# An RWKV-style layer: xn is added to the decay's mix by an accumulating DMA, the decay's first projection has one pass, and the orders of all engines are new

## The chip, the cores and the metric

One Trainium2 chip, one of its cores. The metric is the device time of one execution in microseconds (us). The kernel is written in Bass: each engine has its own instruction stream, and semaphores are the only order between them.

## The reference

One block of a recurrent layer on x of 64 sequences, 64 tokens, 256 features, float32 throughout; 32 heads of 8. Cut to what matters:

```python
xn = _ln(x, ln1_w, ln1_b)
sx = _token_shift(xn, state[:, i1])                 # previous token minus this one
xxx = tanh((xn + sx * maa_x) @ maa_w1)              # 5 groups of 32
xxx = matmul(xxx, maa_w2)                           # 5 groups of 256
x5 = xn[:, :, None] + sx[:, :, None] * (maa_stack + xxx)
w = exp(-exp(time_decay + tanh(x5[:, :, 1] @ decay_w1) @ decay_w2))
r, k, v = x5[:, :, 3] @ Wr.T, x5[:, :, 0] @ Wk.T, x5[:, :, 2] @ Wv.T
g = silu(x5[:, :, 4] @ Wg.T)
def step(s, rkvw):                                  # per head, s is 8 x 8
    a = k_t[:, :, :, None] * v_t[:, :, None, :]
    out = einsum('bhk,bhkd->bhd', r_t, u * a + s)
    return (a + w_t[:, :, :, None] * s, out)
att = groupnorm(outs) * gn_w + gn_b
x = x + att * g @ Wo.T
xn2 = _ln(x, ln2_w, ln2_b); sx2 = _token_shift(xn2, state[:, i0])
rr = sigmoid((xn2 + sx2 * ffn_maa_r) @ ffn_Wr.T)
kk = square(relu((xn2 + sx2 * ffn_maa_k) @ ffn_Wk.T))
x = x + rr * (kk @ ffn_Wv.T)
```

## The kernel before, in words

The 64 sequences are cut into nine chunks of 4, 6, 8, 8, 8, 8, 8, 8 and 6 (SEQS). Features lie on partitions in two halves, tokens along the free dimension, up to 512 per chunk. Each chunk goes through the same stages, and several chunks are in work at once. What an engine does, and in which order, is a list written out by hand: DVE_ORDER, PE_ORDER, ACT_ORDER, POOL_ORDER and SP_ORDER hold pairs of a stage and a lag. Pass i of an engine's loop runs through its list, and stage s with lag k works on chunk i - k. So a stage at the end of a list with lag k, and the same stage at its start with lag k + 1, are the same place. No engine looks for ready work: each waits at the next stage of its list.

The stages, by the names used below. On TensorE: T1 transposes the normalized x; W1 is maa_w1; X01, X2, X3, X4 are the products by maa_w2 (X01 for mixes 0 and 1, X2 and X3 the two halves of mixes 2 and 3, which share the PSUM tile pb, X4 for mix 4); P0, P1, P3, P4 the projections by Wv, Wk, Wr, Wg; D1 and D2 the decay's two projections; CB and BO the bonus (u); S0 to S3 the sums over k of the four units of the recurrence; VR the group norm's variance; WO the product by Wo; T2 transposes for the second norm; RR, KK, Y2 the feed-forward products. On VectorE: shift makes sx and W1's input; mix0 to mix4 make sx * (maa + xxx), where mix2 stands for the first halves of mixes 2 and 3 and mix3 for the second ones (a_mix_pair, L414); a0 to a3 are the products k * v of the four units, sc0 to sc3 their scans along the tokens (L464, four each), rs0 to rs3 their products with r; gate, res, shift2 and out belong to the second half of the layer. The mixes are in the order v, k, w, r, g: mix 2 is the decay's. They are kept in x5, which has four slots: mix n lies in slot n mod 4.

Two buffers hold the units' state (kv, unit q in buffer q mod 2), so a2 must wait for S0 and a3 for S1. S0 to S3 add up in patt on top of BO. GpSimd puts the initial state into kv (s00 to s03), takes the norms' powers (rd1, rd2), and issues accumulating DMAs: ad1, ad3, ad4 add xn to slots of x5 from the third chunk on (FILL = 2), ay adds the feed-forward part to the stored output. SyncE moves v through DRAM (vst), loads it back, repeated over partitions, in two halves (vl0, vl1, tile vrep), loads x (lx, lr) and stores the first residual (sx2). vl0 waits for v's store and for a2 of the chunk before, vl1 for a3 of it; lr waits for the store by sx2 of the chunk before.

xn is added to mixes 0, 1, 3 and 4, by VectorE (add_xn, L392 to L398) or by DMA; to the decay's mix it is not: D1 (L832) makes the projection of xn (L842) and the projection of slot 2 (L846) into the same PSUM tile, waiting only until mix3 is made:

```python
pe.wait_ge(mixed, 5 * c + 4)
pe.wait_ge(k_ready, c + 1)
```

The functions that the diff touches, and what calls them:

Of the kernel before, what the change touches and what calls it, by code (L numbers as in the profile page):

```python
# [12 lines left out]
LORA, DECAY = 32, 64  # L13
# [5 lines left out]
FOLD, DFOLD = P // LORA, P // DECAY  # L19
HF = E // P  # L20
# [11 lines left out]
NQ = JH * HF  # L32


DVE_ORDER = [("rs1", 3), ("shift2", 4), ("mix4", 2), ("sc2", 3), ("a3", 3), ("rs2", 3), ("sc3", 3), ("rs3", 3),
             ("rk", 2), ("out", 4), ("a0", 2), ("shift", 1), ("bonus", 2), ("sc0", 2), ("gate", 3), ("rs0", 2),
             ("mix0", 1), ("mix1", 1), ("res", 3), ("a1", 2), ("a2", 2), ("mix2", 1), ("sc1", 2), ("mix3", 1)]
PE_ORDER = [("X01", 1), ("BO", 2), ("WO", 3), ("S0", 2), ("P0", 1), ("X2", 1), ("X3", 1), ("T2", 3), ("P1", 1),
            ("X4", 1), ("S1", 2), ("RR", 3), ("D1", 1), ("KK", 3), ("D2", 1), ("P3", 1), ("S2", 2), ("Y2", 3),
            ("T1", 0), ("S3", 2), ("CB", 1), ("VR", 2), ("P4", 1), ("W1", 0)]  # L40
ACT_ORDER = [("w", 2), ("r", 2), ("xn", 1), ("sq", 3), ("rstd", 3), ("tg", 2), ("th", 1), ("st", 0),
             ("st2", 3), ("v", 1), ("nrm2", 3), ("xn2", 3), ("k", 1), ("rr", 3), ("thd", 1), ("nrm", 0),
             ("kk", 3)]
POOL_ORDER = [("s02", 3), ("s03", 3), ("ad4", 2), ("s00", 2), ("ad0", 1), ("s01", 2), ("ad1", 1), ("rd1", 0),
              ("ay", 4), ("rd2", 3), ("ad3", 1)]
SP_ORDER = [("vl1", 4), ("vst", 3), ("lx", 1), ("vl0", 3), ("sx2", 5), ("lr", 4)]
LAGS = 5
ADDED = (0, 1, 3, 4)
MIXED = {0: 1, 1: 2, 3: 4, 4: 5}
FILL = 2  # L50
BY_DMA = (1, 3, 4)

VECS = ["ln1_w", "ln1_b", "ln2_w", "ln2_b", "maa_x", "maa0", "maa1", "maa2", "maa3", "maa4",
        "time_decay", "u", "gn_w", "gn_b", "ffn_k", "ffn_r"]
# [12 lines left out]
def build(nc, x, prev, s0, vecs, w1, w2, dw1, dw2, large, consts, out):  # L67

    vscr = nc.dram_tensor("v_scratch", [2, E * T], F32, kind="Internal").ap()
    with ExitStack() as ctx:  # L70
# [12 lines left out]
        dw1_sb = sb("dw1_sb", [P, HF, DECAY])  # L83
# [15 lines left out]
        rs1 = sb("rs1", [P, TT])  # L99
        sh1 = sb("sh1", [P, TT])  # L100
        xhat = sb("xhat", [P, TT, E])
        xn = sb("xn", [P, 2, HF, T])
        sx = sb("sx", [P, HF, T])
        mix = sb("mix", [P, HF, T])
        th = sb("th", [P, 2, T])
        x5 = sb("x5", [P, 4, HF, T])
# [4 lines left out]
        thd = sb("thd", [P, T // DFOLD])  # L111
        sg = sb("sg", [P, 2, JH, T])
        bonus = sb("bonus", [P, 2, JH, T])
# [5 lines left out]
        sq = sb("sq", [P, JH, T])  # L119
        rstd = sb("rstd", [P, T])  # L120
# [3 lines left out]
        rs2 = sb("rs2", [P, TT])  # L124
        sh2 = sb("sh2", [P, TT])
        xn2 = sb("xn2", [P, HF, T])
# [6 lines left out]
        pa = ctx.enter_context(nc.psum_tensor("pa", [P, 2, T], F32))  # L133
# [14 lines left out]
        mixed, rk_ready, bonus_ready, sg_ready = [sem(n) for n in ("mixed", "rk_ready", "bonus_ready", "sg_ready")]  # L148
# [16 lines left out]
        rk, kk_buf, xhat2, sx2, e_buf = th, sq, ob, sq, mix  # L165
# [15 lines left out]
        def x5_slot(n):  # L181
            return n % 4
# [5 lines left out]
        def wait_x5(engine, c, n):  # L188

            if dma_adds(c, n):  # L190
                engine.wait_ge(x5_added[n], 16 * (c + 1 - FILL))
            else:
                engine.wait_ge(x5_ready[n], min(c + 1, FILL) if n in BY_DMA else c + 1)

# [148 lines left out]
        def _(dve):  # L343
# [48 lines left out]
            def add_xn(c, n):  # L392

                nt = extent(c)[1]
                if not dma_adds(c, n):
                    dve.wait_ge(mixed, 5 * c + MIXED[n])
                    dst = x5[:, x5_slot(n), :, 0:nt]
                    dve.tensor_tensor(dst, dst, xn[:, c % 2, :, 0:nt], ALU.add).then_inc(x5_ready[n], 1)  # L398
# [15 lines left out]
            def a_mix_pair(c, p, a):  # L414

                dve.wait_ge(x_done, 4 * c + 2 + a)
                if a == 0 and c >= 1:

                    dve.wait_ge(d1_done, c)
                    dve.wait_ge(pr_done, c)  # L420
                mix_half(c, 2, a, pb[:, 0])
                mix_half(c, 3, a, pb[:, 1]).then_inc(mixed, 1)
                if a == HF - 1:
                    add_xn(c, 3)

            def a_rk(c, p):
# [107 lines left out]
            for i in range(NCH + LAGS):  # L534
                for name, lag in DVE_ORDER:
                    if 0 <= i - lag < NCH:
# [3 lines left out]
        def _(act):  # L540
# [47 lines left out]
            def a_xn(c, p):  # L588
                act.wait_ge(t1_done, c + 1)
                if c >= 2:  # L590

                    for n in ADDED:
                        wait_x5(act, c - 2, n)
# [141 lines left out]
        def _(pe):  # L735
# [94 lines left out]
                project(c, pa, lambda a: weight(name, a), x5[:, x5_slot(n)], done)  # L830

            def d1(c, p):  # L832
                pe.wait_ge(mixed, 5 * c + 4)
                pe.wait_ge(k_ready, c + 1)
                if c == 0:
                    pe.wait_ge(in_dw, 32)
                n = extent(c)[1]
                nf = n // DFOLD

                for a in range(HF):  # L840
                    for f in range(DFOLD):
                        pe.matmul(pa[f * DECAY:(f + 1) * DECAY, 0, 0:nf], dw1_sb[:, a, :],  # L842
                                  xn[:, p, a, f * nf:(f + 1) * nf], start=(a == 0), stop=False)
                for a in range(HF):
                    for f in range(DFOLD):
                        ins = pe.matmul(pa[f * DECAY:(f + 1) * DECAY, 0, 0:nf], dw1_sb[:, a, :],  # L846
                                        x5[:, x5_slot(2), a, f * nf:(f + 1) * nf], start=False, stop=(a == HF - 1))
                ins.then_inc(d1_done, 1)

            def d2(c, p):  # L850
# [145 lines left out]
```

## Time and profile before

| | us |
| --- | --- |
| median of 2 runs | 561.39 (561.1 to 561.69) |
| the profiled execution's own time | 561.0 |
| its span, first to last instruction | 559.1 |
| VectorE busy | 475.6 |
| TensorE busy (matmul) | 461.4 |
| ScalarE busy | 287.6 |
| GpSimd busy | 89.5 |

Times of instructions below come from the one profiled execution. PE is TensorE (its matmuls; PEld its weight loads), DVE VectorE, ACT ScalarE, POOL GpSimd, SP SyncE. A releaser after an arrow is the instruction whose end let a waiting one go. The granted clock is TensorE's: 1.00 is 2.4 GHz, 0.50 is 1.2 GHz.

### The profile page before, as it was taken

The page shows a single profiled execution, that of the slowest core. Times are in us where ns is not written, and L with a number is a line of the kernel's source. Part 1 is how long each engine was busy: PE and PEld are TensorE (multiplying, and loading weights), DVE is VectorE, ACT ScalarE, POOL GpSimd, SP SyncE. Part 2 cuts the span into 40 slices and gives each one's busy share as a digit, 9 for nine tenths or more (in the row PEclk, how much of TensorE's full clock was granted, in tenths as well). Part 3 has the DMA queues.
Part 4 walks back from the last instruction along what each step waited for, and adds up shares of the span by engine and source line. Part 5 has one row for each costly group of instructions (what it writes and reads, how often), then busy time and mean ns, then how long its engine had stood idle before and what let it go on. Part 6 is the DMA issues. An engine that isn't in the chain of part 4 may idle for free.

```text
span 559.1 us, 5698 instructions
## 1 busy us (share of the span) xinstructions
PE 461.4 (83%) x1952; PEld 257.7 (46%) x1952; DVE 475.6 (85%) x492; ACT 287.6 (51%) x623; POOL 89.5 (16%) x91
## 2 busy tenths in 40 slices
PE   0776988999899979998999989997999698557444
PEld 0463543554365435534554445544655364334232
DVE  1459799899999999899999999999999999776221
ACT  5253286287537652685376546646463636332331
POOL 0001012110420042013211320213021211100000
PEclk9999799799899978998899979997999799759859
DMA  8180662775588458744776278816980788100200
GB/s 283 70 201 2 165 147 40 191 192 115 100 193 196 86 108 195 196 94 78 190 193 143 39 164 202 189 21 125 223 195 3 135 170 183 38 29 0 38 0 28
DMA packets 26692, 69.32 MB, mean 124 GB/s; under 512 B 1576, under 2 KB 19624, under 8 KB 24232
## 3 DMA queue, kind: packets, MB, share of 16 engines
q1 hardware_dynamic: 19416, 54.55, 39.2%
q0 software_dynamic: 7248, 14.42, 15.3%
q8 instruction: 15, 0.25, 0.2%
q14 instruction: 13, 0.11, 0.1%
HBM read 46.15 MB, written 12.19 MB: 104 GB/s over the span
## 4 chain that ended last, share of the span: by engine, by line
PE 41%; issue 26%; DVE 20%; ACT 7%; POOL 4%; DMA 1%; POOLq 0%; DVEq 0%; SPq 0%; ACTq 0%
PE pa L747 11%; PE pc L754 9%; DVE kv L464 6%; PE pc L747 4%; DVE x L389 3%; DVE kv L454 3%; PE patt L888 3%; PE pb L814 3%; POOL out L330 2%; PE pc L739 2%; DVE kv L472 2%; PE pb L857 2%; PE pb L785 1%; ACT ob L578 1%; POOL rs L311 1%
## 5 line engine op out<-in xcount | busy, mean ns | idle before, releaser
L464 DVE TENSOR_TENSOR_SCAN kv<-w_sb,kv 128x512 f32<-128x512 f32 (+2 forms) x144 | 147.1, 1083 | 0.0
L747 PE MATMUL pa<-x,large_sb 128*128 128x512 f32 (+2 forms) x288 | 132.1, 607 | 2.8 <-DVE x L398 2.3
L747 PEld LDWEIGHTS pa<-x,large_sb 128*128 128x128 f32 x288 | 60.2, 216 | 64.2 <-issue 51.0
L472 DVE TENSOR_TENSOR kv<-kv,r_sb 128x2048 f32<-128x2048 f32 (+2 forms) x36 | 73.7, 2048 | 0.4
L454 DVE TENSOR_TENSOR kv<-vrep,k_sb 128x2016 f32<-128x2016 f32 (+2 forms) x36 | 71.7, 2012 | 0.0
L321 POOL COPY kv<-s_sb 128x32 f32<-128x32 f32 (+2 forms) x36 | 34.1, 949 | 186.3 <-PE patt L888 167.2
L785 PE MATMUL pb<-th,w_sb 32*128 32x512 f32 (+2 forms) x108 | 41.6, 708 | 19.3 <-DVE x L389 19.3
L389 DVE SCALAR_TENSOR_TENSOR x<-pb,vec_sb,sx 128x512 f32<-128x512 f32 (+2 forms) x72 | 46.1, 681 | 11.2 <-PE pb L814 6.8
L302 POOL DMA_DIRECT2D x<-xn x21 | 19.7, 936 | 170.1 <-DVE x L389 170.1
L547 ACT ACTIVATE ob<-xres 128x256 f32<-128x256 f32 x32 | 12.9, 405 | 59.1 <-DVE xres L496 59.1
L311 POOL TENSOR_TENSOR rs<-var,neg_half 128x4 f32<-128x4 f32 (+2 forms) x18 | 29.7, 1652 | 65.5 <-ACT var L554 65.5
L754 PE MATMUL pc<-large_sb,xr 128*128 128x256 f32 x128 | 34.3, 426 | 6.5 <-DVE xr L507 6.5
L754 PE MATMUL pc<-large_sb,att 128*128 128x256 f32 x128 | 32.2, 408 | 4.9 <-DVE att L488 4.9
L888 PE MATMUL patt<-kv,const_sb 128*32 128x512 f32 (+2 forms) x288 | 35.6, 567 | 0.2 <-DVE kv L472 0.2
L754 PEld LDWEIGHTS pc<-large_sb,xr 128*128 128x128 f32 x128 | 26.6, 214 | 17.9 <-DVE xr L507 9.0
L739 PE MATMUL pc<-const_sb,ob 128*128 128x128 f32 x64 | 15.5, 417 | 22.1 <-ACT ob L578 22.1
L707 ACT ACTIVATE trr<-pc 128x1024 f32<-128x1024 f32 (+2 forms) x9 | 8.4, 929 | 47.8 <-PE pc L754 47.8
L754 PEld LDWEIGHTS pc<-large_sb,att 128*128 128x128 f32 x128 | 26.7, 209 | 13.5 <-DVE att L488 6.4
L754 PE MATMUL pc<-large_sb,sq 128*128 128x256 f32 x128 | 30.0, 386 | 3.2 <-ACT sq L716 3.2
L747 PE MATMUL pc<-xk,large_sb 128*128 128x512 f32 (+2 forms) x72 | 29.8, 557 | 2.2 <-ACT trr L707 2.2
L754 PEld LDWEIGHTS pc<-large_sb,sq 128*128 128x128 f32 x128 | 23.6, 190 | 13.0 <-issue 5.7
L785 PEld LDWEIGHTS pb<-th,w_sb 32*128 32x128 f32 x108 | 13.2, 219 | 32.4 <-DVE x L389 26.1
(89 smaller groups left out, 727.2 us busy)
## 6 DMA issues: line engine op xcount, KB each, us to landing
vrep<-v_scratch SPq DMA_DIRECT2D x12, 2048.0 KB, 13.7
x<-xn POOLq DMA_DIRECT2D x18, 512.0 KB, 7.7
vrep<-v_scratch SPq DMA_DIRECT2D x4, 1536.0 KB, 10.7
x_tok<-in_x SPq DMA_DIRECT2D x6, 512.0 KB, 9.6
v_scratch<-v_sb SPq DMA_DIRECT2D x12, 256.0 KB
xres<-in_x SPq DMA_DIRECT2D x6, 512.0 KB, 4.2
out<-xres SPq DMA_DIRECT2D x6, 512.0 KB, 15.5
out<-trr POOLq DMA_DIRECT2D x6, 512.0 KB, 7.1
```

The lines of the kernel that those rows point to most:

```text
L302: pool.dma_start(x5[:, x5_slot(n), :, 0:nt], xn[:, c % 2, :, 0:nt], accum_op=ALU.add).then_inc(x5_added[n], 16)
L311: pool.tensor_tensor(rs[:, 0:n], var[:, 0:n], neg_half[:, 0:n], ALU.pow).then_inc(done, 1)
L321: pool.tensor_copy(kv[:, q % 2, :, 0:nb, 0], s0_sb[:, half, G4 * j:G4 * (j + 1), FIRST[c]:FIRST[c] + nb]).then_inc(s0_put, 1)
L389: return dve.scalar_tensor_tensor(out=x5[:, x5_slot(n), a, 0:nt], in0=src[:, 0:nt], scalar=vec(f"maa{g}", a), in1=sx[:, a, 0:nt], op0=ALU. ...
L454: dve.tensor_tensor(kv[:, q % 2, :, 0:nb, 1:L], vv[:, G4 * j:G4 * (j + 1), :, 0:L - 1], kk, ALU.mult).then_inc(kv_ready, 1)
L464: ins = dve.tensor_tensor_scan(flat, w_sb[:, p, q % HF, 0:nb].rearrange("p b t -> p (b t)"), flat, 0.0, ALU.mult, ALU.add)
L472: dve.tensor_tensor(flat, flat, r_sb[:, p, q % HF:q % HF + 1, 0:n].broadcast_to([P, G4, n]), ALU.mult).then_inc(rs_ready, 1)
L739: ins = pe.transpose(dst[:, a, t * P:(t + 1) * P], src[:, t, a * P:(a + 1) * P], ident)
L747: ins = pe.matmul(dst[:, m, 0:n], w(a)[:, m * P:(m + 1) * P], src[:, a, 0:n], start=(a == 0), stop=(a == HF - 1))
L754: ins = pe.matmul(pc_tok[:, t], src[:, a, t * P:(t + 1) * P], w(a), start=(a == 0), stop=(a == HF - 1))
L785: return pe.matmul(dst[:, 0:nt], w2_sb[rows, a * P:(a + 1) * P], th[rows, 0, 0:nt], start=True, stop=True)
L888: ins = pe.matmul(patt[d * H:(d + 1) * H, j, 0:n], sum_k[:, half, :], kv[:, q % 2, d, 0:nb].rearrange("p b t -> p (b t)"), start=False, st ...
```

## The change

The decay's mix gets xn added like the others: by VectorE for the first two chunks, by an accumulating DMA issued from GpSimd (stage ad2) from the third on. Mix 2 counts as added once mix3 is made (MIXED[2] = 4). D1 makes one projection, of slot 2, and waits for that slot's addition. The five orders are new.

```diff
--- before.py
+++ after.py
@@ -32,23 +32,23 @@
 NQ = JH * HF
 
 
-DVE_ORDER = [("rs1", 3), ("shift2", 4), ("mix4", 2), ("sc2", 3), ("a3", 3), ("rs2", 3), ("sc3", 3), ("rs3", 3),
-             ("rk", 2), ("out", 4), ("a0", 2), ("shift", 1), ("bonus", 2), ("sc0", 2), ("gate", 3), ("rs0", 2),
-             ("mix0", 1), ("mix1", 1), ("res", 3), ("a1", 2), ("a2", 2), ("mix2", 1), ("sc1", 2), ("mix3", 1)]
-PE_ORDER = [("X01", 1), ("BO", 2), ("WO", 3), ("S0", 2), ("P0", 1), ("X2", 1), ("X3", 1), ("T2", 3), ("P1", 1),
-            ("X4", 1), ("S1", 2), ("RR", 3), ("D1", 1), ("KK", 3), ("D2", 1), ("P3", 1), ("S2", 2), ("Y2", 3),
-            ("T1", 0), ("S3", 2), ("CB", 1), ("VR", 2), ("P4", 1), ("W1", 0)]
-ACT_ORDER = [("w", 2), ("r", 2), ("xn", 1), ("sq", 3), ("rstd", 3), ("tg", 2), ("th", 1), ("st", 0),
-             ("st2", 3), ("v", 1), ("nrm2", 3), ("xn2", 3), ("k", 1), ("rr", 3), ("thd", 1), ("nrm", 0),
-             ("kk", 3)]
-POOL_ORDER = [("s02", 3), ("s03", 3), ("ad4", 2), ("s00", 2), ("ad0", 1), ("s01", 2), ("ad1", 1), ("rd1", 0),
-              ("ay", 4), ("rd2", 3), ("ad3", 1)]
-SP_ORDER = [("vl1", 4), ("vst", 3), ("lx", 1), ("vl0", 3), ("sx2", 5), ("lr", 4)]
+DVE_ORDER = [("a3", 3), ("mix4", 2), ("sc2", 3), ("sc3", 3), ("rs2", 3), ("rs3", 3), ("rk", 2), ("out", 4),
+             ("a0", 2), ("shift", 1), ("bonus", 2), ("sc0", 2), ("gate", 3), ("rs0", 2), ("mix0", 1),
+             ("res", 3), ("mix1", 1), ("a1", 2), ("mix2", 1), ("sc1", 2), ("mix3", 1), ("rs1", 2),
+             ("shift2", 3), ("a2", 2)]
+PE_ORDER = [("P4", 2), ("W1", 1), ("X01", 1), ("WO", 3), ("X2", 1), ("P0", 1), ("BO", 2), ("X3", 1), ("T2", 3),
+            ("S0", 2), ("P1", 1), ("S1", 2), ("X4", 1), ("RR", 3), ("D1", 1), ("KK", 3), ("D2", 1), ("P3", 1),
+            ("Y2", 3), ("S2", 2), ("T1", 0), ("S3", 2), ("CB", 1), ("VR", 2)]
+ACT_ORDER = [("sq", 3), ("rstd", 3), ("tg", 2), ("th", 1), ("st", 0), ("st2", 3), ("nrm2", 3), ("v", 1),
+             ("xn2", 3), ("nrm", 0), ("k", 1), ("rr", 3), ("thd", 1), ("kk", 3), ("w", 1), ("r", 1), ("xn", 0)]
+POOL_ORDER = [("s02", 3), ("ad3", 2), ("ad4", 2), ("s03", 3), ("ad0", 1), ("s00", 2), ("s01", 2), ("ad1", 1),
+              ("ay", 4), ("rd2", 3), ("rd1", 0), ("ad2", 1)]
+SP_ORDER = [("vl0", 3), ("vl1", 3), ("sx2", 5), ("lx", 1), ("lr", 4), ("vst", 2)]
 LAGS = 5
-ADDED = (0, 1, 3, 4)
-MIXED = {0: 1, 1: 2, 3: 4, 4: 5}
+ADDED = (0, 1, 2, 3, 4)
+MIXED = {0: 1, 1: 2, 2: 4, 3: 4, 4: 5}
 FILL = 2
-BY_DMA = (1, 3, 4)
+BY_DMA = (1, 2, 3, 4)
 
 VECS = ["ln1_w", "ln1_b", "ln2_w", "ln2_b", "maa_x", "maa0", "maa1", "maa2", "maa3", "maa4",
         "time_decay", "u", "gn_w", "gn_b", "ffn_k", "ffn_r"]
@@ -421,6 +421,7 @@
                 mix_half(c, 2, a, pb[:, 0])
                 mix_half(c, 3, a, pb[:, 1]).then_inc(mixed, 1)
                 if a == HF - 1:
+                    add_xn(c, 2)
                     add_xn(c, 3)
 
             def a_rk(c, p):
@@ -830,7 +831,7 @@
                 project(c, pa, lambda a: weight(name, a), x5[:, x5_slot(n)], done)
 
             def d1(c, p):
-                pe.wait_ge(mixed, 5 * c + 4)
+                wait_x5(pe, c, 2)
                 pe.wait_ge(k_ready, c + 1)
                 if c == 0:
                     pe.wait_ge(in_dw, 32)
@@ -839,12 +840,8 @@
 
                 for a in range(HF):
                     for f in range(DFOLD):
-                        pe.matmul(pa[f * DECAY:(f + 1) * DECAY, 0, 0:nf], dw1_sb[:, a, :],
-                                  xn[:, p, a, f * nf:(f + 1) * nf], start=(a == 0), stop=False)
-                for a in range(HF):
-                    for f in range(DFOLD):
                         ins = pe.matmul(pa[f * DECAY:(f + 1) * DECAY, 0, 0:nf], dw1_sb[:, a, :],
-                                        x5[:, x5_slot(2), a, f * nf:(f + 1) * nf], start=False, stop=(a == HF - 1))
+                                        x5[:, x5_slot(2), a, f * nf:(f + 1) * nf], start=(a == 0), stop=(a == HF - 1))
                 ins.then_inc(d1_done, 1)
 
             def d2(c, p):
```

`wait_x5(pe, c, 2)` waits for the DMA's semaphore from the third chunk on, for VectorE's before. ScalarE's xn stage, which writes the xn buffer again two chunks later, waits for all of ADDED, so for the new addition too.

## Rows read from the trace of the kernel before

**Rows 1.** The page, part 1: busy time, share of the span, instructions of each engine.
```profile
PE 461.4 (83%) x1952; PEld 257.7 (46%) x1952; DVE 475.6 (85%) x492; ACT 287.6 (51%) x623; POOL 89.5 (16%) x91
```

**Rows 2.** The view of waits, VectorE, 60 to 490 us: total, times, longest.
```profile
DVE x L389 <- PE pb L814: 4.7, 2, 3.3
DVE xres L496 <- PE pc L754: 4.4, 2, 3.7
DVE trr L516 <- PE pc L754: 3.7, 4, 1.8
```

**Rows 3.** Timeline of VectorE, 205 to 270 us: start, duration, line, operation, count.
```profile
212.78 1.20 DVE L503 TENSOR_TENSOR sq<-xn 128x1008 f32<-128x1008 f32 x1
214.01 1.42 DVE L507 SCALAR_TENSOR_TENSOR xr<-sq,vec_sb,xn 128x512 f32<-128x512 f32 x2
...
218.12 4.56 DVE L464 TENSOR_TENSOR_SCAN kv<-w_sb,kv 128x512 f32<-128x512 f32 x4
222.60 2.23 DVE L454 TENSOR_TENSOR kv<-vrep,k_sb 128x2016 f32<-128x2016 f32 x1
224.75 2.28 DVE L472 TENSOR_TENSOR kv<-kv,r_sb 128x2048 f32<-128x2048 f32 x1
...
254.74 1.22 DVE L398 TENSOR_TENSOR x<-x,xn 128x1024 f32<-128x1024 f32 x1
255.88 1.40 DVE L389 SCALAR_TENSOR_TENSOR x<-pb,vec_sb,sx 128x512 f32<-128x512 f32 x2
```

**Rows 4.** Timeline of TensorE, 248 to 270 us (brackets: idle time before).
```profile
250.75 3.55 PE L879 MATMUL patt<-bonus,const_sb 128*128 128x512 f32 x4
254.09 3.79 PE L754 MATMUL pc<-large_sb,att 128*128 128x256 f32 x16
...
258.81 3.70 PE L747 MATMUL pa<-x,large_sb 128*128 128x512 f32 x8
...
265.08 1.13 PE L785 MATMUL pb<-th,w_sb 32*128 32x512 f32 x4 [1.51 <-DVE x L389]
267.49 1.44 PE L739 MATMUL pc<-const_sb,ob 128*128 128x128 f32 x8 [1.29 <-ACT ob L578]
```

**Rows 5.** Timeline of TensorE, 204 to 223 us.
```profile
204.78 2.08 PE L785 MATMUL pb<-th,w_sb 32*128 32x512 f32 x4 [3.15 <-DVE x L389]
...
209.30 5.68 PE L747 MATMUL pa<-x,large_sb 128*128 128x512 f32 x8
214.81 1.95 PE L814 MATMUL pb<-th,w_sb 128*128 128x128 f32 x16
...
217.69 3.72 PE L754 MATMUL pc<-large_sb,xr 128*128 128x256 f32 x16
221.34 1.08 PE L842 MATMUL pa<-xn,dw_sb 128*64 128x256 f32 x8
```

**Rows 6.** Windows: busy time (instructions) by engine, granted clock, DMA share, GB/s.
```profile
204.80:213.30 8.50, 7.83 (x17) 3.94 (x18) 8.50 (x9) 4.10 (x10) 2.04 (x2) 0.50 0.63 146
213.30:247.90 34.60, 34.60 (x160) 19.28 (x158) 32.67 (x30) 20.38 (x27) 3.44 (x4) 1.00 0.81 187
247.90:250.70 2.80, 1.92 (x12) 0.68 (x8) 2.77 (x5) 2.65 (x11) 0.00 (x0) 1.00 0.00 0
250.70:254.30 3.60, 3.60 (x7) 1.52 (x6) 3.60 (x4) 2.07 (x9) 0.00 (x0) 0.54 0.02 5
```

**Rows 7.** DMA issues at 210.8, 218.5, 214.8, 215.4, 231.8 us: size, us to landing.
```profile
x<-xn POOLq DMA_DIRECT2D x1, 512.0 KB, 8.9
...
x<-xn POOLq DMA_DIRECT2D x1, 512.0 KB, 12.1
...
vrep<-v_scratch SPq DMA_DIRECT2D x1, 2048.0 KB, 14.2
...
out<-xres SPq DMA_DIRECT2D x1, 512.0 KB, 16.3
...
xres<-in_x SPq DMA_DIRECT2D x1, 512.0 KB, 4.0
```

## The prediction

> **What bounds the kernel now.** I read the busy shares of the page first: VectorE 475.6 us, 85% of the span, TensorE 461.4 [rows 1]. Neither share says who rules, so next came VectorE's waits from 60 to 490 us, the stretch in which both engines have work of several chunks [rows 2]. They come to 12.8 us in 430: VectorE is 97% busy there, so it is the bound, and only three kinds of its waits are to be had: mix4 on X4 (4.7 us, twice, the longest 3.3), out on Y2 (3.7, four times), res on WO (4.4, of which 3.7 is one wait in the tail). All three end on TensorE. Third, TensorE's order in one period [rows 4, 5] and its granted clock [rows 6]: around mix2 and mix3 it idles (3.15 us before X3), the clock then stands at 0.50 (1.2 GHz of 2.4) for 8.5 us, and from there to the next projection by W1 it is busy without a gap for 34.6 us. So TensorE is late with X4, Y2 and WO because it has idled and then run slowly, not because its work exceeds the period. The rest of the span is head and tail, chains through all engines.
>
> I call the chunks of a period A (being mixed), B (recurrence) and C (output). At full size VectorE's work in a period is four scans of 4.5 us, four products and four reads of 2.2, five mixes of 1.4, seven shorter steps of about 1.2, gate 2.8 and shift2 4.1 (1.2 and twice 1.4 and a first column), so some 58 us [rows 3]; where a step follows another at once I count 0.05 to 0.1 less than its row.
>
> **Part 1: D1.** Eight of sixteen matmul records go, per full chunk 1.08 us of TensorE [rows 5], some 9 us over nine chunks. None of it is on VectorE, so it counts only where VectorE waits for something behind D1: Y2, hence out. In exchange D1 of the third chunk and on waits for a DMA that is issued when mix3 has ended. The nearest rows are the adds for x5 slot 3, issued at just that place: 8.9 us to landing here, and 12.1 for the one that has a vrep load beside it [rows 7]. The new add goes first, the one for slot 3 queues behind it. From the end of mix3 TensorE has S1 (it waits for rs1, 2.2, and takes 1.0), X4 1.95 and RR 3.7 ahead of D1 [rows 3, 5], 8.9 us; with T2, S0 and P1, which stand behind X3 and before them, it is about 10.2. The DMA lands 8.9 us, and the short time of its issue, behind the end of mix3. So D1 waits 0 to some 2 or 3 us (12.1) and I take 0: the vrep loads, which made the slow row slow, are issued only after a2, 8.5 us behind mix3. Queued behind a late D1 are KK, D2, P3, Y2; out would see it first, with 2.3 us to spare (part 3).
>
> On the row of 12.1 us beside 8.9: the Trainium skill, DMA: Bandwidth & Descriptors, section "Issuing engines are not separate DMA queues", says that DMAs started from SyncE and GpSimd end up on the same 16 engines and interleave. That speaks against the change, since it adds 512 KB per chunk just where the vrep loads come; by it the add for slot 3 and so P3 would be up to 3 us late.
>
> **Part 2: adds on VectorE.** The first two chunks' adds aren't by DMA, so VectorE gets two new ones. One of 8 sequences takes 1.22 [rows 3]; 4 and 6 sequences give 0.61 + 0.92 = 1.5 us, on the bound. The first lies in the head, where VectorE waits for others; I count it in full.
>
> **Part 3: the orders.** Much of them is a rotation of the lists (what stood last with lag k stands first with lag k+1), which costs nothing. What really moves:
>
> mix4 goes behind a2 and a3 and X4 has S1 ahead of it. mix4 gains two products (2.2 each at full size [rows 3]) and loses 1.0. The 4.7 us of its waits go; of the first, 3.3 long, in a period of the smallest chunks (products 1.2), up to 3.3 - 2.4 + 0.6 = 1.5 can stay: I take 0.8.
>
> Y2 goes ahead of S2, D1 is shorter by 1.0, S0 comes in. From the end of mix3 VectorE has 26.7 us to out (rs1 2.2, shift2 4.1, a2 and a3 2.2 each, mix4 1.4, two scans of 4.5, two reads of 2.2, rk 1.2 [rows 3]); TensorE needs some 25.7 from the end of X3 at the full clock (T2 1.4, S0 and S1 1.0 each, P1, KK and P3 3.6 each, X4 and D2 1.8 each, RR and Y2 3.7 each, D1 1.0, less the overlap of their ends [rows 4, 5]), and X3 ends at least 1.36 before the end of mix3. Spare: 2.3 us. The 3.7 us of out go.
>
> BO goes behind P0, so WO comes right behind X01 and waits for gate. From there rs0, mix0 and its add, 4.8 us, lie ahead of res; WO takes 3.7 [rows 3, 4]. The 0.7 us of res in mid-kernel go, and 1.1 us is spare.
>
> X2 goes ahead of P0 and waits for mix1, which now follows res. This is the place that I trust least. TensorE idles up to 3.7 us before X2, and then X2 1.0, P0 3.6, BO 1.8 and X3 1.1 stand between mix1 and mix3: 7.5 us [rows 4, 5]. VectorE has a1 2.2, mix2 1.4 and sc1 4.5 in that time, 8.1 [rows 3]. Spare: 0.6 us. Before, P0 and BO were done ahead of it. At 0.50 of clock the same four take up to twice as long: X3 2.08 for 1.13, a projection 5.68 for 3.7, BO 3.55, so some 1.8 at the full clock [rows 4, 5]. The trace has low stretches of 8.5 and of 3.6 us, the short one behind a stretch with only 0.88 us of idle time (2.80 less 1.92) [rows 6]. One of 3.4 adds 1.7 to the chain, and mix3 waits 1.1; if it falls on WO, res waits 0.6. TensorE's idle time per period is now in three pieces (0.9 for tanh, about 2 before WO, up to 3.7 before X2), so I expect one short low stretch in most periods, at one of these places: 0.7 a period, six periods, 4.2 us. Bounds: 0, and 6 x 2.8 = 16.8 with the long stretch on the chain each time.
>
> SyncE: a2 and a3 are neighbours, so vl0 and vl1 are issued together, behind a2's end, and x2's store and xres's load come behind both. a0 of A follows 19.4 us later (a3, mix4, two scans, two reads, rk, out), vl0 takes 14.2 [rows 7]: covered. res of B comes 37.6 us later (the period's 58.1 less the 20.5 from res to a2's end); two loads of 14.2, the store's 2.1 behind them (16.3 - 14.2) and 4.0 for the load are 34.5: covered by 3 us. GpSimd issues one DMA more ahead of s02, and s03 now comes behind the add for slot 4; sc2 and sc3 stand two products and a mix, and a scan more, behind the steps that release them: covered. ACT's order is all but rotated; nrm2 ahead of v helps T2 and puts v_scratch's store 1 to 2 us later, still before a2.
>
> In the tail S2 stands behind Y2, so S3, and with it the last chunk's chain, is about 1 us later (the sums of one unit); a2 behind shift2 is hidden by the last RR, KK, Y2. WO ahead of BO takes 0 to 1.8 off res's tail wait of 3.7, if the clock lets it. Together +0.6, between -0.8 and +1.0. Head: X2 ahead of P0 makes v and thus vl0 of chunk 0 some 2 us later, about what VectorE has in center_s0 before a0; 0.
>
> **Sum.** -4.7 - 3.7 - 0.7 + 1.5 + 0.8 + 4.2 + 0.6 = -2.0 us against the profiled execution's 561.0: 559.0. The median of the runs shown is 0.4 above it: 559.4.
>
> **Rivals.**
> (a) All clock, no gain kept. TensorE's gap before X2 is as long as the one that put the clock down for 8.5 us, and it is followed by work that VectorE waits for at once. The chain takes 10.9 us against 8.1, mix3 waits 2.8 in six periods: -9.1 + 1.5 + 1.5 + 16.8 + 1.0 = +11.7, 573.1, slower. It begins to cost once the chain has lost over 0.6 us, and it makes the kernel slower than before once mix3 and res wait 1.0 us a period (4.2 + 2.0, over six). For it: the long gap of 3.15 us was followed by the long low stretch [rows 5, 6]. Against: WO runs just ahead of the gap, P0 just behind it, and both are dense; before, X2, X3 and the transposes surrounded the gap. The Trainium skill, TensorE: Matmul & The Clock Gate, section "Why this matters for your kernels", names idle gaps between bursts of matmuls as what takes the engine back to the half clock. By that rule this rival holds in every period, and the time would be its 573.1.
> (b) No new stall. The clock stays up or falls where nothing waits: -9.1 + 1.5 - 0.8 = -8.4, 553.0. For it: VectorE's waits vanish by the count of every slack at the full clock.
> (c) DMA. vl0, vl1, three adds and x2's store crowd into some 30 us; D1, P3 or res wait 2 us in each of seven periods, of which out's and WO's slack takes half: +7 instead of +4.2 on top of part of it, 561 to 565.
> (d) Only D1's shortening works and the orders give back what they take: then at most out's 3.7 us goes, less the new adds' 1.5, 559.2, which no time could tell from the forecast; the waits would.
>
> **How the numbers follow.** Forecast (556.5 to 562) 0.5; (b) 0.2, 550 to 556; (a) in part or in full 0.17, 563 to 575; (c) 0.13, 561 to 565. Two percent, 11 us, is about what a measurement tells from no change: faster needs more than all waits that can go, 0.04; slower needs nearly all of (a), 0.07; within, 0.89. The range takes in (b)'s sum and most of (a): 553 to 571.
>
> **What the changed profile would show.** No idle time of VectorE ahead of mix4 and out; rows of mix3 waiting for X3 (L389 on L785), 0 to 1.1 us each; WO starting at gate's end; the clock's low stretch after WO or on P0; the 72 records of the first pass of D1 gone; D1 starting when RR ends, without idle time; 28 transfers of xn into x5 in place of 21. Wrong would be: a wait of 2 us and more for X3 in each period; D1 or P3 waiting for a DMA; a0 or res waiting for one; a tail longer by over 1.5 us.

## The result, and the profile after

| | us |
| --- | --- |
| kernel before, median of 10 runs | 560.37 (557.28 to 561.72) |
| changed kernel, median of 11 runs | 571.51 (568.51 to 574.45) |
| ratio, 95% interval | 1.0205 (1.0172 to 1.0239) |
| profiled execution of the changed kernel: time, span | 574.45, 572.5 |

The change makes the kernel 2% slower. 559.4 was forecast, and 571.5 is above the range too. A kernel's executions differ among themselves by up to some 10 us: medians here are over all of them, while ratios leave out those more than 1.5% above the fastest of their kernel. The profiled execution lies 2.9 above its median, that of before 0.6 above, so I compare where time goes in them, 13.4 us of span, beside a second profile of the changed kernel.

The page, part 1, answers to [rows 1]:

```profile
PE 455.8 (80%) x1880; PEld 250.9 (44%) x1880; DVE 476.5 (83%) x494; ACT 288.6 (50%) x623; POOL 88.9 (16%) x98
```

TensorE has 72 records and 5.6 us less, VectorE two instructions and 0.9 us more. The work is what the change says; VectorE's share of the span fell, so the new time is waiting.

Where it lies shows in the starts of one VectorE step, shift (L372), of successive chunks. First the kernel before, chunks 2, 3, 4 and 8:

```profile
78.09 0.19 DVE L372 TENSOR_TENSOR sx<-prev_sb,xn 128x16 f32<-128x16 f32 x1
125.27 0.20 DVE L372 TENSOR_TENSOR sx<-prev_sb,xn 128x16 f32<-128x16 f32 x1
180.74 0.18 DVE L372 TENSOR_TENSOR sx<-prev_sb,xn 128x16 f32<-128x16 f32 x1
...
415.26 0.19 DVE L372 TENSOR_TENSOR sx<-prev_sb,xn 128x12 f32<-128x12 f32 x1
```

The same in the changed kernel:

```profile
81.43 0.19 DVE L372 TENSOR_TENSOR sx<-prev_sb,xn 128x16 f32<-128x16 f32 x1 [0.91 <-ACT xn L599]
130.63 0.18 DVE L372 TENSOR_TENSOR sx<-prev_sb,xn 128x16 f32<-128x16 f32 x1
192.38 0.18 DVE L372 TENSOR_TENSOR sx<-prev_sb,xn 128x16 f32<-128x16 f32 x1
...
427.31 0.17 DVE L372 TENSOR_TENSOR sx<-prev_sb,xn 128x12 f32<-128x12 f32 x1
```

Differences of these starts give four parts of the span:

| | head, to chunk 2 | chunk 2 to 4 | chunk 4 to 8 | the rest |
| --- | --- | --- | --- | --- |
| before | 78.1 | 102.7 | 234.5 | 143.8 |
| changed | 81.4 | 111.0 | 234.9 | 145.2 |
| changed, second profile (below) | 79.6 | 111.0 | 237.3 | 146.4 |

So 8.3 of 13.4 us (8.4 of 15.2 in the second profile) come in two periods, those in which the chunks have just reached full size; the later full-size periods cost 0.4 (2.8). I had priced a typical full-size period, and read my waits there. The worst is chunk 3's, 61.8 us against 55.5. Windows over exactly that period (busy us by engine in the order PE, PEld, DVE, ACT, POOL, then the clock), before:

```profile
125.30:180.70 55.40, 51.77 (x213) 27.26 (x213) 55.23 (x54) 32.64 (x69) 9.92 (x11) 0.94 0.69 151
```

and changed:

```profile
130.60:192.40 61.80, 53.97 (x202) 27.29 (x202) 55.48 (x55) 31.95 (x68) 11.21 (x11) 0.89 0.69 152
```

VectorE works 55.2 and 55.5 us in it: before it had no wait, now it waits 6.2. These are the waits (VectorE's timeline; the bracket is the idle time before and its releaser). The first, of a0, lies 2 us ahead of the period; the other three are the 6.2:

```profile
128.46 2.26 DVE L455 TENSOR_TENSOR kv<-vrep,k_sb 128x2016 f32<-128x2016 f32 x1 [1.36 <-issue]
144.78 1.41 DVE L389 SCALAR_TENSOR_TENSOR x<-pa,vec_sb,sx 128x512 f32<-128x512 f32 x2 [1.37 <-PE pb L786]
149.25 0.95 DVE L497 TENSOR_TENSOR xres<-xres,pc 128x768 f32<-128x768 f32 x1 [1.79 <-PE pc L755]
162.51 1.41 DVE L389 SCALAR_TENSOR_TENSOR x<-pb,vec_sb,sx 128x512 f32<-128x512 f32 x2 [3.02 <-PE pb L786]
```

mix0, res and mix3 wait one after the other, each for TensorE. TensorE's timeline shows why it is late:

```profile
134.18 5.40 PE L748 MATMUL pa<-x,large_sb 128*128 128x512 f32 x8 [3.27 <-DMA x<-xn]
...
144.67 4.54 PE L755 MATMUL pc<-large_sb,att 128*128 128x256 f32 x12
151.58 1.99 PE L786 MATMUL pb<-th,w_sb 32*128 32x512 f32 x4 [2.37 <-DVE x L389]
153.49 6.19 PE L748 MATMUL pa<-x,large_sb 128*128 128x512 f32 x8
159.52 1.88 PE L876 MATMUL patt<-bonus,const_sb 128*128 128x512 f32 x4
161.33 1.13 PE L786 MATMUL pb<-th,w_sb 32*128 32x512 f32 x4
```

It begins with P4 at 134.18: 3.27 us for the addition of xn to mix 4, an old DMA that no part of my sum priced. P4 then takes 5.40 us (3.70 at the full clock), X01 and WO come late behind it, WO at 4.54 (2.86 for the same rows in e4 below), then X2 waits for mix1 and the stretch behind the gap is slow again (P0 6.19), and X3 is late. The DMAs issued from 112 to 120 us show the first cause (size, us to landing):

```profile
vrep<-v_scratch SPq DMA_DIRECT2D x2, 2048.0 KB, 18.3
x<-xn POOLq DMA_DIRECT2D x1, 512.0 KB, 18.6
```

Against 14.2 and 12.1 us in [rows 7]. SyncE's new list issues the two 2 MB loads of vrep one right behind the other, and the addition issued beside them lands, in the six full-size periods, after 18.6, 19.5, 19.7, 19.6, 16.5 and 13.4 us. P4 had no wait for it in the kernel before; now it waits four times, 7.0 us in all.

The second cause is where [rows 5] had 3.15 us ahead of X3. TensorE in the next period, changed kernel:

```profile
210.77 2.08 PE L786 MATMUL pb<-th,w_sb 32*128 32x512 f32 x4 [3.46 <-DVE x L389]
212.78 5.56 PE L748 MATMUL pa<-x,large_sb 128*128 128x512 f32 x8
218.18 1.88 PE L876 MATMUL patt<-bonus,const_sb 128*128 128x512 f32 x4
219.99 1.13 PE L786 MATMUL pb<-th,w_sb 32*128 32x512 f32 x4
```

X2, P0, BO and X3 take 10.3 us from mix1's end, and mix3 waits 2.38 for them. The gap is now ahead of work that VectorE needs at once; before, mix2's half had been made ahead of the gap.

VectorE's waits from 60 to 490 us answer to [rows 2]:

```profile
DVE x L389 <- PE pb L786: 13.3, 6, 3.0
DVE xres L497 <- PE pc L755: 4.5, 4, 1.8
DVE kv L455 <- issue: 1.9, 2, 1.4
...
DVE x L389 <- PE pb L815: 0.5, 1, 0.5
```

mix4 waits 0.5 for 4.7 and out no more at all: what the orders were to remove, they removed. mix0 and mix3 (L786) wait 13.3, of which mix3 11.9 in five, res 4.5 and a0 1.9 in their place; the tail's wait for res, 3.6, is still there at 495.

### The profile page after: what moved, and what is told of

Same layout as the page of the kernel before. It is cut to its first block and busy times, and to the rows that moved or that the text cites. A ratio compares the mean times of both kernels' runs of the same rounds, so it can differ in the third digit from the quotient of the medians.

```text
span 572.5 us, 5570 instructions
## 1 busy us (share of the span) xinstructions
PE 455.8 (80%) x1880; PEld 250.9 (44%) x1880; DVE 476.5 (83%) x494; ACT 288.6 (50%) x623; POOL 88.9 (16%) x98
## 5 line engine op out<-in xcount | busy, mean ns | idle before, releaser
L748 PE MATMUL pa<-x,large_sb 128*128 128x512 f32 (+2 forms) x288 | 130.1, 599 | 7.7 <-DMA x<-xn 7.0
L748 PEld LDWEIGHTS pa<-x,large_sb 128*128 128x128 f32 x288 | 57.8, 208 | 76.5 <-issue 59.5
L302 POOL DMA_DIRECT2D x<-xn x28 | 26.0, 930 | 243.5 <-DVE x L389 243.5
L786 PE MATMUL pb<-th,w_sb 32*128 32x512 f32 (+2 forms) x108 | 40.7, 678 | 26.4 <-DVE x L389 26.4
L755 PE MATMUL pc<-large_sb,att 128*128 128x256 f32 x128 | 40.2, 482 | 12.5 <-DVE att L489 12.4
L755 PEld LDWEIGHTS pc<-large_sb,att 128*128 128x128 f32 x128 | 30.8, 246 | 24.9 <-DVE att L489 17.5
L755 PE MATMUL pc<-large_sb,xr 128*128 128x256 f32 x128 | 31.1, 397 | 5.2 <-DVE xr L508 5.2
L311 POOL TENSOR_TENSOR rs<-var,neg_half 128x4 f32<-128x4 f32 (+2 forms) x18 | 21.8, 1236 | 63.7 <-ACT var L555 63.7
L755 PEld LDWEIGHTS pc<-large_sb,sq 128*128 128x128 f32 x128 | 25.3, 199 | 11.9 <-ACT sq L717 5.4
L755 PEld LDWEIGHTS pc<-large_sb,xr 128*128 128x128 f32 x128 | 24.9, 200 | 10.2 <-DVE xr L508 6.9
L786 PEld LDWEIGHTS pb<-th,w_sb 32*128 32x128 f32 x108 | 13.1, 209 | 36.8 <-DVE x L389 31.1
L599 ACT ACTIVATE xn<-pa,vec_sb 128x512 f32<-128x512 f32 (+2 forms) x18 | 12.2, 727 | 29.8 <-PE pa L740 29.8
## 6 DMA issues: line engine op xcount, KB each, us to landing
vrep<-v_scratch SPq DMA_DIRECT2D x12, 2048.0 KB, 18.6
```

What stands on the lines that cost most here:

```text
L302: pool.dma_start(x5[:, x5_slot(n), :, 0:nt], xn[:, c % 2, :, 0:nt], accum_op=ALU.add).then_inc(x5_added[n], 16)
L311: pool.tensor_tensor(rs[:, 0:n], var[:, 0:n], neg_half[:, 0:n], ALU.pow).then_inc(done, 1)
L748: ins = pe.matmul(dst[:, m, 0:n], w(a)[:, m * P:(m + 1) * P], src[:, a, 0:n], start=(a == 0), stop=(a == HF - 1))
L755: ins = pe.matmul(pc_tok[:, t], src[:, a, t * P:(t + 1) * P], w(a), start=(a == 0), stop=(a == HF - 1))
L786: return pe.matmul(dst[:, 0:nt], w2_sb[rows, a * P:(a + 1) * P], th[rows, 0, 0:nt], start=True, stop=True)
```

## The experiments

Ratios are to the kernel before, run beside each. The matmuls that some kernels add compute nothing that is kept: their result is overwritten.

**Path or orders.** One kernel has the new addition and the short D1 in the old orders (the addition's issue ahead of that for mix 3), the other the new orders with the old D1 and no new addition.

```diff
 e1: five ORDER lists of before, POOL: ("rd2", 3), ("ad2", 1), ("ad3", 1)
 e2: before.py with the five new lists, without ("ad2", 1)
```

> The orders of before, with the new addition and the one-pass decay projection (ad2 stands ahead of ad3 in GpSimd's list). Theory 1, the loss comes from TensorE's new order around mix1 to mix3: this run has none of it and gains what part 1 promised, out's waits of 3.7 us less the two new adds of VectorE: 557 to 561, ratio to before 0.995 to 1.00. Theory 2, the loss comes from the DMA that D1 now waits for and from the transfers it adds: D1 waits, out and res get later, 567 or more.

> The new orders with the decay's two-pass projection as before, without the new addition. Theory 1 (order): as slow as the changed kernel or 1 to 3 us slower still, since TensorE has 1 us more a period: 569 to 575, with mix3 waiting for X3 by 2 to 3 us in most periods. Theory 2 (DMA): within 3 us of before's 560.

Measured 572.3 us, 1.025 (1.0188 to 1.0313), and 573.5, 1.0263 (1.0208 to 1.0318). Each half alone costs as much as both together. The orders: VectorE's waits for L785 are 15.5 us, and P4 waits 6.8 for the addition to mix 4 with no new addition in the kernel, so the crowding comes from the list of SyncE, not from the 512 KB more. The path: my expectation for it was wrong. TensorE's waits in that kernel:

```profile
PE pa L748 <- DMA x<-xn: 12.0, 5, 4.8
...
PE pa L843 <- DMA x<-xn: 3.7, 2, 3.2
```

In the old orders the addition to mix 3 lands late. Of the two that are issued at about 104 us in that kernel the new one lands after 6.8 us and the one to mix 3 after 15.8; a load of vrep is issued at 106.6. P3 waits 12.0 us, D1 3.7, and out (8.8) and rk (5.9) for them. In the changed kernel the same two land after 8.3 and 9.7, as the first load of vrep comes some 6 us behind the second of them. So the one-pass D1 costs 12.7 us in the old orders and nothing that can be told in the new ones (571.5 with it, 573.5 without).

**The chain ahead of mix3.** Only the place of X2 is put back in e14, that of BO as well in e3.

```diff
-("WO", 3), ("X2", 1), ("P0", 1), ("BO", 2), ("X3", 1)
+("WO", 3), ("P0", 1), ("X2", 1), ("BO", 2), ("X3", 1)              e14
+("BO", 2), ("WO", 3), ("P0", 1), ("X2", 1), ("X3", 1)              e3
```

> The changed kernel with two moves on TensorE undone: BO stands ahead of WO again and P0 ahead of X2; all else new. Theory 1: P0 and BO are done before X2, so mix3's waits (11.9 us in five periods) go and with them most of the loss: 556 to 563. Theory 2 (DMA) and theory 3 (the adjacent vrep loads and late fourth addition): no change, 568 to 573.

> The changed kernel with X2 behind P0 again and nothing else undone (WO stays ahead of BO). Chain theory: mix3 has X2, BO and X3 behind mix1 but P0 made before, its waits go, res keeps its place; the third period still waits for the addition for mix 4: 563 to 568. If the place of X2 doesn't matter: 570 to 573.

Measured 570.4, 1.0178 (1.0134 to 1.0222), for e3 and 569.8, 1.0185 (1.0121 to 1.025), for e14. The chain isn't the whole loss. In e3 mix3 waits no more at all from 60 to 490 us: what is left at L786, 5.2 us, is mix2's (1.30) and mix0's (3.89). But res waits 12.2, seven times, and chunk 3's period is 63.0 us, with P4 still behind the DMA:

```profile
128.77 5.93 PE L748 MATMUL pa<-x,large_sb 128*128 128x512 f32 x8 [4.88 <-DMA x<-xn]
```

**The two loads.** Only the second load of vrep goes behind the loads of x:

```diff
-SP_ORDER = [("vl0", 3), ("vl1", 3), ("sx2", 5), ("lx", 1), ("lr", 4), ("vst", 2)]
+SP_ORDER = [("vl0", 3), ("sx2", 5), ("lx", 1), ("lr", 4), ("vl1", 3), ("vst", 2)]   e9
+SP_ORDER = [("vl1", 4), ("vst", 3), ("lx", 1), ("vl0", 3), ("sx2", 5), ("lr", 4)]   e5, as before
```

> The changed kernel with SyncE's list as vl0, sx2, lx, lr, vl1, vst: the second vrep load is parted from the first again, but x's load does not stand ahead of vl0 as it did in the run with the old list. DMA theory: the addition for mix 4 lands in under 15 us, TensorE's wait for it at P4 goes, and VectorE's a0 does not wait for vrep either, as it did by 4.5 us with the old list: 565 to 569. If the old list was slower for another reason than its place of x's load: 573 or more.

> The changed kernel with SyncE's order of before: the second vrep load is issued behind x's and xres's transfers again, some 17 us behind the first. DMA theory: the addition for mix 4 shares the 16 engines with one vrep load, not two, and lands in 10 to 13 us instead of 16 to 20; TensorE's waits for it at P4 (7.0 us, the longest 3.3 in the third chunk) go, the period of the third chunk to the fourth falls from 61.8 to 56 to 58: 564 to 568 in all. Clock theory alone (the wait for the transfer doesn't matter): 569 to 573.

e9: 572.0 us, 1.0125 (1.0037 to 1.0214). The interval reaches past the 1.0205 of the changed kernel, so by time alone no gain is shown; what the profile (an execution of 575.9 us) shows is the place. DMAs of that kernel, issued from 112 to 120:

```profile
vrep<-v_scratch SPq DMA_DIRECT2D x1, 2048.0 KB, 13.6
x<-xn POOLq DMA_DIRECT2D x1, 512.0 KB, 13.6
```

The addition lands 5.0 us sooner, P4 waits for no DMA any more, and chunk 3's period is 56.7 for 61.8. mix3 still waits, in all eight chunks behind the first, 16.0 us, and the later parts are longer in that execution (238.9 and 150.1 for 234.9 and 145.2). So the late DMA has to do with that period's loss, and isn't the rest. e5: 578.5, 1.033 (1.0263 to 1.0397), the wrong way. P4 doesn't wait there either, but the load of x now stands ahead of vl0 and a0 waits 5.7 in two, 4.5 once. So SyncE's old list doesn't fit the other new orders.

**Clock.** Three matmuls in the gap ahead of X2 (e4), with SyncE's old list (e6), with e9's (e13), and in two more gaps (e10).

```diff
+                if a == 0 and c >= 1:                # x2(c, p, a), ahead of its wait for the mix
+                    wait_x5(pe, c, 0)
+                    for _ in range(3):
+                        pe.matmul(pa[:, 0, 0:extent(c)[1]], weight("Wv", 0)[:, 0:P],
+                                  x5[:, 0, 0, 0:extent(c)[1]], start=True, stop=True)
```

> The changed kernel with three matmuls of P0's own first product made ahead of X2 from the second chunk on and overwritten afterwards: 2.6 us of work in TensorE's gap of 3.5 us, no result changed. Clock theory (the gap before X2 puts the clock down and the slow P0 and BO behind it make mix3 wait): the clock stays up over P0, mix3's waits fall under 1 us each, and added work makes the kernel faster, 560 to 566. Order theory alone (the four products are too long at any clock): no faster, 570 to 575.

> Both at once: SyncE's order of before and three filler matmuls ahead of X2. If the gap before X2 and the late addition are two separate causes, their gains add: 558 to 563. If the filler takes away what the late addition costs too (by keeping the clock up through it), no faster than the filler alone, 562 to 566.

> The changed kernel with the second vrep load parted from the first (list vl0, sx2, lx, lr, vl1, vst) and three fillers ahead of X2. If the late addition and the clock in the chain are two causes whose gains add: third period under 57 us, mix3's waits under 1 us, 558 to 562. If the filler alone had all the gain: 563 to 566.

> The changed kernel with fillers in three of TensorE's waits: ahead of X2 (three, from the second chunk on), ahead of W1 of the second chunk (four), ahead of P4 (three in the third chunk, one later). Clock theory carried to its end: head and third period run at the full clock too, and the time falls below the 564.7 of the first filler run, 558 to 562. If the rest of the loss is the waits themselves (for the transfer, for the chain): 564 to 567.

e4: 564.7 us, 1.009 (1.0051 to 1.013): useless work makes the kernel 6.8 us faster. TensorE at the same place:

```profile
201.38 2.84 PE L807 MATMUL pa<-x,large_sb 128*128 128x512 f32 x6 [1.06 <-DVE x L398]
204.16 1.13 PE L786 MATMUL pb<-th,w_sb 32*128 32x512 f32 x4
205.21 3.70 PE L748 MATMUL pa<-x,large_sb 128*128 128x512 f32 x8
208.75 1.88 PE L881 MATMUL patt<-bonus,const_sb 128*128 128x512 f32 x4
210.56 1.13 PE L786 MATMUL pb<-th,w_sb 32*128 32x512 f32 x4
```

X2, P0, BO and X3 take 7.5 us, the sum I had made at the full clock, and the waits at L786 are 2.9 us in four for 13.3 in six. And in chunk 3's period P4 still waits for the addition (18.4 us to landing), yet the period is 55.6 us and VectorE waits 0.3 in it:

```profile
133.21 3.70 PE L748 MATMUL pa<-x,large_sb 128*128 128x512 f32 x8 [3.08 <-DMA x<-xn]
```

So the late DMA costs almost nothing by itself; it costs 6.2 us where P4, WO and P0 behind it run slowly. (The filler of this period stands behind P4, so it isn't what kept P4 at the full clock; what did isn't shown.) In e10, with a filler ahead of P4 as well, P4 has waited 3.62 us and takes 6.61 at the half clock, and the period is 60.8:

```profile
137.33 6.61 PE L748 MATMUL pa<-x,large_sb 128*128 128x512 f32 x8 [3.62 <-DMA x<-xn]
```

e10: 567.7, 1.0127 (1.0055 to 1.0198), 6 us above the range that I expected: with more matmuls the slow stretches lie elsewhere, and not always in a harmless place. e6: 570.3, 1.0195 (1.0134 to 1.0256). e13: 566.1, 1.0119 (1.0092 to 1.0146), so parting the loads adds nothing to the filler, whose period was cured already.

**Both causes together.**

> X2 behind P0 and the second vrep load parted from the first. If the chain and the two adjacent loads are the whole loss: 557 to 561, no different from before. If a third cause is in the new orders or in the new addition: 564 or more.

> The last one with two fillers in TensorE's gap behind X3, where it waits for the second norm. Clock theory: the low stretches of the mid-kernel shorten and what VectorE still waits for X4, Y2 or WO goes: 2 to 5 us below the run without them, 553 to 557; it may beat the kernel before and the one before with fillers (555.4).

> The changed kernel with X2 behind P0 and BO ahead of WO, as before the change, and SyncE's list parted (second vrep load behind the left and right loads of x). Theory (the chain ahead of mix 3 and the two adjacent vrep loads are the loss, and the place of BO in the first chunks adds to the head): third period 55 to 57 us, no wait of P4 for the addition for mix 4, start of chunk 2 at 77 to 79, time 557 to 562. Rival (the waits move to VectorE's res, as with the two orders alone put back): 566 or more, with res waiting over 8 us in all.

> The same with two matmuls whose result is overwritten ahead of X3 from chunk 2 on, as they were put into the kernel before (555.4). Theory (what is left is TensorE's clock at the gap behind P0): 553 to 558. Rival (the wait for res decides): 563 or more, no better than the same without them.

| kernel | X2 behind P0 | BO ahead of WO | vl1 parted | filler | us | ratio (95%) |
| --- | --- | --- | --- | --- | --- | --- |
| e15 | yes | no | yes | no | 568.3 | 1.0169 (1.011 to 1.0229) |
| e16 | yes | no | yes | behind X3 | 571.0 | 1.0207 (1.0158 to 1.0256) |
| e17 | yes | yes | yes | no | 562.2 | 1.0025 (0.9978 to 1.0073) |
| e18 | yes | yes | yes | ahead of X3 | 561.3 | 1.0016 (0.9986 to 1.0047) |

e17 can't be told from the kernel before. It keeps the new addition, the short D1, VectorE's, ScalarE's and GpSimd's new orders and the rest of TensorE's, so undoing the three places together takes the loss away. Whether all three are needed isn't shown: no kernel has BO's place and SyncE's list undone with X2 left in its new one. e16's filler, expected to bring 2 to 5 us, brought none. Chunk 3's period in e17, in which VectorE waits 0.4 us in all:

```profile
123.40:179.40 56.00, 50.87 (x205) 26.05 (x204) 55.44 (x55) 32.96 (x70) 12.79 (x12) 0.94 0.76 169
```

Its parts of the span are 76.7, 102.7, 230.5 and 144.6: the second is that of before (102.7) again. Its profile is of a short execution (556.5, median 562.2), so it shows places better than sizes.

BO's place, the third of them, I had missed. TensorE in chunk 1 of the changed kernel:

```profile
53.96 1.65 PE L786 MATMUL pb<-th,w_sb 32*128 32x384 f32 x4 [3.29 <-DVE x L389]
55.54 4.82 PE L748 MATMUL pa<-x,large_sb 128*128 128x384 f32 x8
60.20 1.03 PE L876 MATMUL patt<-bonus,const_sb 128*128 128x256 f32 x4
61.15 0.91 PE L786 MATMUL pb<-th,w_sb 32*128 32x384 f32 x4
```

and of e17:

```profile
47.35 1.13 PE L876 MATMUL patt<-bonus,const_sb 128*128 128x256 f32 x4
49.66 2.85 PE L748 MATMUL pa<-x,large_sb 128*128 128x384 f32 x8 [1.18 <-DVE x L398]
52.44 0.91 PE L786 MATMUL pb<-th,w_sb 32*128 32x384 f32 x4
54.60 0.91 PE L786 MATMUL pb<-th,w_sb 32*128 32x384 f32 x4 [1.25 <-DVE x L389]
```

BO covers 1.1 us of a gap right behind X01, and P0 runs at full clock. Shift of chunk 1 to shift of chunk 2 takes 36.4 us before, 36.6 in e3, 36.5 in e17 and 39.3 in e18; with BO behind P0 it takes 41.1 and 37.9 (changed, twice), 38.6 (e9), 40.8 (e14), 39.9 (e15) and 40.7 (e16). Not all of that is BO's. W1 of chunk 1 runs before BO's place matters; up to it e3 and e14 do the same work in the same order, and it follows the same gap, but it takes 1.53 us in e3 and 2.90 in e14:

```profile
43.04 1.53 PE L774 MATMUL pb<-mix,w_sb 128*128 128x384 f32 x4 [3.72 <-DVE bonus L440]
44.39 2.90 PE L774 MATMUL pb<-mix,w_sb 128*128 128x384 f32 x4 [3.73 <-DVE bonus L440]
```

X01 is late behind the slow one, and mix0 waits 3.97 us for 0.89. That is 3.1 of the 4.2 us by which e14's 40.8 is above e3's 36.6, and it is the clock of that execution, not the order. The changed kernel has it too (2.90, mix0 3.96), and so has e18, with BO ahead of WO (mix0 3.38). So how much of the 1.4% between e15 and e17 is BO, these profiles don't say: in e15 chunk 0's period is also 3.8 us longer, with the same order in it.

**Smaller ones, and the kernel before.**

```diff
 e8, VectorE: -("mix0", 1), ("res", 3), ("mix1", 1)  +("mix0", 1), ("mix1", 1), ("res", 3)
 e7, before: +two matmuls into pc ahead of X3 from chunk 2 on, waiting only for X2
 e11, e7 from chunk 1 on: +four ahead of chunk 1's W1
 e12: the changed kernel again
```

> The changed kernel with VectorE's mix1 ahead of res, so X2, P0, BO and X3 may start 1.2 us earlier while mix3 stays where it is. Chain theory (the four products between mix1 and mix3 are too long for 8.1 us): mix3's waits of 11.9 us in five periods shrink by up to 1.2 each and res has 1.4 us more room: 565 to 569. If only the late addition matters: 570 to 573.

> The kernel before with two filler matmuls into pc in its gap of 2.3 to 3.2 us ahead of X3, from the third chunk on. Clock theory: the low stretch of 6.8 us behind that gap goes or shortens, X4 and Y2 are earlier, VectorE's waits of 12.8 us between 60 and 490 us shrink to under 7: 553 to 558. If the clock doesn't matter before: 559 to 562.

> The kernel before with two fillers ahead of X3 from the second chunk on and four ahead of W1 of the second chunk. If the head's slow stretch costs what its rows show (up to 4 us, in some executions), the median falls below the 555.4 of the run with fillers from the third chunk on: 551 to 554. If not, 555 to 557.

> The changed kernel once more, unchanged, for a second profiled execution. If the loss sits in the first three periods by its own order of work, they are 8 to 13 us longer than before's again; if it was this one execution's clock, the loss is spread otherwise. 568 to 574.

e8 569.5, 1.0178 (1.0117 to 1.024), little. e12 572.1, 1.023 (1.0154 to 1.0307): the loss is there again, and its profile is the second one in the table. e7 555.4, 0.9934 (0.99 to 0.9968); e11 555.5, 0.9925 (0.9884 to 0.9965): the kernel before with useless matmuls in its gap beats both kernels and all others here. Rows of e7 at the gap where [rows 5] had X3 2.08 and P1 5.68, in the same period:

```profile
204.42 1.13 PE L785 MATMUL pb<-th,w_sb 32*128 32x512 f32 x4
205.47 1.98 PE L806 MATMUL pc<-x,large_sb 128*128 128x512 f32 x4
207.39 1.13 PE L785 MATMUL pb<-th,w_sb 32*128 32x512 f32 x4
...
210.69 3.60 PE L747 MATMUL pa<-x,large_sb 128*128 128x512 f32 x8
```

e18 is e17 with that same filler and gains nothing (1.0016 against 1.0025): e17's X3 at 201.63 is slow too (2.06 us), but VectorE waits only 1.7 us for L786 from 60 to 500, so there was little to win.

## Why the prediction was wrong

It was wrong in sign and by 12.1 us. Two terms of the sum were wrong in the place where most of the loss lies, SyncE's 0 and the 4.2 for new waits; a third, the head's 0, missed 3.3.

**Right.** The 72 records and D1: it waits for its DMA 1.8 us in all, 0.7 at most. The adds, +1.5, measured +0.9 busy. mix4 -4.7 and out -3.7: their waits went, 4.2 and all of it. These steps hold, and they are 8 us that the kernel should have gained. e17, too, waits nothing for out and 2.0 for mix4, and is no faster than before by its median all the same; where the rest goes, its one profile doesn't say.

**Failed: SyncE, "covered".** The step looked at a0 and res, the readers of what SyncE loads. Both were nearly right (1.9 us of a0, res's load never late). It didn't ask what else is in flight beside two loads issued together. That was the addition to mix 4: 18.6 us to landing, P4 behind it waits 3.27 and, slow after it, delays X01, WO and X2. The prediction even had this DMA's row, and took it for another: the 12.1 us of [rows 7], issued at 218.5, read as an addition to slot 3, is the one to mix 4, which VectorE had just made:

```profile
216.80 1.41 DVE L389 SCALAR_TENSOR_TENSOR x<-pb,vec_sb,sx 128x512 f32<-128x512 f32 x2
```

Priced at 0; in chunk 3's period it goes with 5 us (61.8, and 56.7 when the loads are parted), but only together with the clock: e4 has nearly the same wait, and VectorE waits 0.3 there. Rival (c) had crowded DMAs, but put the waits on D1, P3 and res. The Trainium skill, DMA: Bandwidth & Descriptors, section "Issuing engines are not separate DMA queues", says that DMAs of different issuing engines run on the same 16 engines and interleave. The 18.6 us beside two loads and 13.6 beside one agree with it, but it bit an old DMA, not the new one that I had applied it to.

**Failed: the term of 4.2 for new waits, "one short low stretch in most periods".** The place was right, the one that I trusted least; the size wasn't. mix3 waits 11.9 us in five periods and res 4.5 in four. The long low stretch that I kept for rival (a) came at chunks 3 and 4 (P0 6.19 and 5.56), the short one at 271.87 (5.04). With the gap filled, the chain is the 7.5 us of my sum and the kernel 6.8 us faster, so the order alone, at the full clock, wouldn't have cost this.

**Failed: the head at 0 and BO's move as a saving.** I took BO's move for -0.7 (res in mid-kernel). res waits more than before, and the head is 3.3 us longer (1.5 in the second profile). The first period's 0.8 was priced for mix4; the waits of chunk 1 are mix0 3.96 and mix3 2.70, where before had 0.90 and none. Of these mix0's comes from W1 at the half clock, which the new place of BO doesn't explain; what the head owes to the orders stays open.

**Tail**, +0.6, with bounds of -0.8 and +1.0: the last part is 145.2 for 143.8, +1.4.

Rival (a) gave 573.1, 1.6 from the measured median, but only its mechanism at mix3 is shown, and in four or five periods, not six at 2.8. From chunk 4 to 8, where it should cost most, the changed kernel is as fast as before (234.9 for 234.5): the removed waits pay for the new ones there. What I hadn't taken together with it are the DMA of chunk 3's period and the head. That its sum comes near is luck. The Trainium skill, TensorE: Matmul & The Clock Gate, section "Why this matters for your kernels", names idle gaps between bursts of matmuls as what takes the clock down; the trace agrees behind 3.46 us (X2 2.08), not in each period: at 387.92 X2 follows 2.63 us of gap in 1.13, the low stretch having fallen on WO (5.41) ahead of that gap.

What stays open: how the loss splits over the three places, why e3 and e14, with one order more or less undone, are equal, and what makes the clock fall behind one gap of TensorE and not behind another of the same length (3.73 us in e14, 3.72 in e3).

## What to carry to other kernels

When two transfers become neighbours in a queue's list, price every other DMA that is in flight beside them and who waits for it, not only the readers of the two. Price the periods in which the work is still growing, and the head, by their own rows: 11.6 of the 13.4 us lie there, and my sum was made in a steady period. Where an engine's clock falls behind its gaps, as TensorE's did here, put the gap ahead of work that nobody waits for, or fill it, in one place first, as filling three was no better than one (e10, e4). Each cause undone alone left at least 0.9%, so undo them together before calling a theory dead.

## What the runs showed of the hardware

Matmuls whose result is thrown away, in a gap that was there anyway, made two kernels faster: 0.7% the one before, 1.2% the changed one. Gaps of 3.46 and 2.37 us were each followed by a projection at the half clock (5.56 and 6.19 us for 3.70); one of 2.63 wasn't. Behind a gap of 3.7 us with the same work ahead of it W1 took 1.53 us in one execution and 2.90 in another. A 512 KB addition by DMA took 8.9 us to land, 12.1 beside one 2 MB load [rows 7] (13.6 in e9), and 13.4 to 19.7 beside two, four of six over 18.
